# A reciprocal square root of six columns: one power on GpSimd in steps up to 13, Newton on VectorE after them

## The edit

The tile `nhalf`, until now a scratch of Newton, is set to -0.5 once by GpSimd. In the steps -1 to 13 GpSimd waits for the step's variances and writes `root` = `var` ** `nhalf`, six columns of 128 partitions. VectorE signals the variances, runs the same fillers without Newton between them, and then waits for the root. From step 14 on Newton runs on VectorE as before, with its counter starting at step 14.

```diff
+        POOLED = COUNT_STEPS
...
+            pool.memset(nhalf[:, :], -0.5).then_inc(s["half_made"], 1)
...
+            pool.wait_ge(s["half_made"], 1)
+            for i in range(FIRST + 1, POOLED):
+                pool.wait_ge(s["ms_ready"], i + 3)
+                some(pool, s["rb_in_psum"], i - 2)
+                nc.gpsimd.tensor_tensor(root[:, :], var[:, :], nhalf[:, :], ALU.pow).then_inc(s["root_ready"], 1)
...
                 fillers += [sort_found] * min(NEWTON_LINKS - len(fillers), max(0, sort_to - sort_n[0]))
-                if on(i, -1) or on(i, 2) or on(i, 4):
+                if FIRST < i < POOLED:
+                    last.then_inc(s["ms_ready"], 1)
+                    for filler in fillers:
+                        filler()
+                    dve.wait_ge(s["root_ready"], i + 2)
+                elif on(i, -1) or on(i, 2) or on(i, 4):
                     link("ms_ready", i + 3, last)
                     if peeled:
                         some(dve, s["rb_in_psum"], i - 2)
-                    rsqrt("newton", var[:, :], root[:, :], nhalf[:, :], newt[:, :], i + 1, fillers).then_inc(s["root_ready"], 1)
+                    rsqrt("newton", var[:, :], root[:, :], nhalf[:, :], newt[:, :], i - POOLED, fillers).then_inc(s["root_ready"], 1)
                     dve.wait_ge(s["root_ready"], i + 2)
```

More of the change, by code:

```diff
@@ L327, in build @@
                  "setup_chain", "be2_ready", "b2_ready", "idx_out", "edge_chain", "gate_chain", "comb_chain", "ln1_stats", "ln1_mv", "ln2_stats",
-                 "ln2_mv", "ms_ready", "newton", "root_ready", "rb_in_psum", "rb_ready", "gate_newton", "agg_in",
+                 "ln2_mv", "ms_ready", "newton", "root_ready", "half_made", "rb_in_psum", "rb_ready", "gate_newton", "agg_in",
                  "gates_e", "gates_exp", "gates_ready", "hh_in_psum", "hh_ready", "eo_in_psum", "eo_used",
```

## The program it belongs to

```python
def _layernorm(x, axis=-1, eps=1e-05):
    m = jnp.mean(x, axis=axis, keepdims=True)
    v = jnp.var(x, axis=axis, keepdims=True)
    return (x - m) / jnp.sqrt(v + eps)
def _rmsnorm(h, w, eps=RMS_EPS):
    var = jnp.mean(jnp.square(h), axis=-1, keepdims=True)
    return h * jax.lax.rsqrt(var + eps) * w

# graph layer
agg = epsilon * x + jnp.einsum('bnm,bmd->bnd', adjacency, x)      # x is layernormed
h = jax.nn.silu(_rmsnorm(jnp.einsum('bnd,dh->bnh', agg, W1) + b1, rms_weight))
out = jnp.einsum('bnh,hd->bnd', h, W2) + b2
# second layer, on _layernorm(x + out)
e = leaky_relu(a_src[src] + a_dst[dst])                           # per edge, then a softmax by dst
agg = jax.ops.segment_sum(h[src] * alpha[:, :, None], dst, num_segments=M)
scores = _layernorm(agg, ln_gamma, ln_beta) ...                   # top 2 of 4 experts
out = out + g[..., None] * (gelu(x @ W1[ei] + b1[ei]) @ W2[ei] + b2[ei])
```

## Where the time went without the edit

| | |
|---|---|
| time, median of three | 1101.53 us |
| the profiled execution: time, span | 1100.97 us, 1099.2 us |
| VectorE (DVE) busy | 896.2 us, 82% |
| TensorE (PE) busy | 766.0 us, 70% |
| GpSimd (POOL) busy | 580.9 us, 53% |
| ScalarE (ACT) busy | 418.9 us, 38% |
| stretch 125 to 165 us (steps 4 to 7): DVE, PE, ACT busy; clock | 38.69, 34.53, 31.72 of 40 us; 0.83 |
| stretch 165 to 205 us (steps 8 to 10): DVE, PE, ACT busy; clock | 35.53, 33.85, 30.29 of 40 us; 0.83 |
| stretch 260 to 420 us (later steps): DVE, PE, ACT, POOL busy; clock | 135.01, 134.79, 54.60, 116.85 of 160 us; 0.96 |

### Profiler output for the unedited kernel

How to read it: one execution, slowest core, us unless ns; L and a number is a source line. 1 busy time by engine, 2 the same in 40 slices (tenths; PEclk the granted TensorE clock), 3 DMA queues, 4 the chain that set the end, 5 groups by cost and what they waited for, 6 DMA issues and landing times. The chain is left out here.

```text
span 1099.2 us, 15947 instructions
## 1 busy us (share of the span) xinstructions
PE 766.0 (70%) x4636; PEld 628.1 (57%) x4636; DVE 896.2 (82%) x3028; ACT 418.9 (38%) x1036; POOL 580.9 (53%) x529
## 2 busy tenths in 40 slices
PE   0103888889998977969999999999996303444323
PEld 0102677767777766857888888888884202131123
DVE  7998998977888878999799940588887688988388
ACT  1008777763333334534555555100001212426223
POOL 2000000007777760067777777888888777787400
PEclk9999888889999987989999999755555555566656
DMA  7000111112222112122222220000000112334401
GB/s 247 4 15 15 39 47 31 47 40 51 60 59 52 32 9 27 58 66 48 87 67 71 83 66 9 8 7 7 6 7 8 42 14 58 104 111 135 111 20 39
DMA packets 72794, 55.14 MB, mean 50 GB/s; under 512 B 32534, under 2 KB 65433, under 8 KB 72732
## 3 DMA queue, kind: packets, MB, share of 16 engines
q1 hardware_dynamic: 56204, 48.72, 14.1%
q0 software_dynamic: 16384, 5.54, 6.0%
q10 hardware_dynamic: 144, 0.20, 0.0%
HBM read 36.65 MB, written 17.76 MB: 49 GB/s over the span
## 5 line engine op out<-in xcount | busy, mean ns | idle before, releaser
L564 POOL DMA_INDIRECT sb_arena<-table,sb_arena x384 | 445.9, 1161 | 171.0 <-issue 116.8
L548 POOL DMA_INDIRECT sb_late<-lists,sb_window_at x128 | 128.0, 1000 | 279.7 <-DMA lists<-sb_arena 238.0
L744 PE MATMUL ps_four<-sb_late 128*128 128x64 bf16 x1064 | 137.6, 301 | 3.6 <-DVE sb_late L1398 0.8
L1396 DVE TENSOR_TENSOR sb_late<-sb_far_lo,sb_iota_lo 128x1792 bf16<-128x1792 bf16 x76 | 83.0, 1092 | 69.2 <-PE ps_four L744 66.8
L744 PEld LDWEIGHTS ps_four<-sb_late 128*128 128x128 bf16 x1064 | 122.6, 143 | 18.4 <-DVE sb_late L1398 16.3
L717 PE MATMUL ps_four<-sb_we,sb_arena 128*128 128x128 f32 x1024 | 131.3, 281 | 0.0
L717 PEld LDWEIGHTS ps_four<-sb_we,sb_arena 128*128 128x128 f32 x1024 | 119.1, 191 | 14.5 <-issue 14.5
L709 PE MATMUL ps_H<-sb_x2nT,sb_we 128*128 (+1 forms) x512 | 125.2, 390 | 1.6 <-DVE sb_be_parts L1177 1.6
L932 ACT ACTIVATE sb_arena<-ps_H,sb_be_c 128x256 f32<-128x256 f32 x256 | 107.3, 471 | 31.0 <-PE ps_H L709 29.3
L709 PEld LDWEIGHTS ps_H<-sb_x2nT,sb_we 128*128 128x128 f32 x512 | 95.7, 197 | 13.0 <-DVE sb_be_parts L1177 1.8
L864 ACT ACTIVATE sb_arena<-sb_arena,sb_owner_mid 128x368 f32<-128x368 f32 x128 | 76.6, 598 | 52.5 <-DVE sb_arena L1140 49.6
(11 more groups left out here) (278 smaller groups left out, 1391.2 us busy)
## 6 DMA issues: line engine op xcount, KB each, us to landing
outputs<-sb_arena SPq DMA_DIRECT2D x24, 512.0 KB, 2.7
sb_arena<-outputs SPq DMA_DIRECT2D x12, 1024.0 KB, 6.7
sb_arena<-in_adj SPq DMA_DIRECT2D x32, 256.0 KB, 2.9
sb_arena<-table,sb_arena POOLq DMA_INDIRECT x384, 2.8
sb_x2nT<-in_L_ffn_edge_index SPq DMA_DIRECT2D x8, 512.0 KB, 7.5
sb_xs<-in_x SPq DMA_DIRECT2D x32, 128.0 KB, 2.5
out_x<-sb_xs SPq DMA_DIRECT2D x12, 256.0 KB, 2.6
sb_late<-lists,sb_window_at POOLq DMA_INDIRECT x128
```

What stands on the lines that cost most here:

```text
L548: pool.indirect_dma_start(bk.bitcast(i32)[:, p * WINDOW:(p + 1) * WINDOW], None, lists, bass.IndirectOffsetOnAxis(ap=window_at[:, p:p + 1] ...
L564: pool.indirect_dma_start(rows[:, g, c, o, :], None, table[0:M, :], bass.IndirectOffsetOnAxis(ap=idxT[:, at:at + 1], axis=0), bounds_check ...
L744: last = nc.tensor.matmul(ps_F, hot_lo[k][:, :, c], hot_hi[k][:, :, c], start=(first and c == 0), stop=(end and c == FB - 1))
L1396: V.tensor_tensor(hot_lo[k], far_lo[:, bass.ds(b * FB, FB)].unsqueeze(1).to_broadcast([P, P, FB]), iota_lo[:, :, :], ALU.is_equal)
```

## A guess before measuring

VectorE was taken to bound the sorting steps, beside a TensorE-ScalarE loop slowed at the lower clock. Gains of 4, 1.6, 0 and 1.4 us were counted as 7 us: 1094.5 us, range 1087 to 1099.5.

## Measured

The kernel needs nearly the same time, 0.40% less.

The changed kernel takes 1095.87 us (median of 7 runs, 1094.86 to 1098.46) against 1101.56 us (7 runs, 1099.60 to 1102.04): a ratio of 0.9960, 95% interval 0.9946 to 0.9974, or 5.7 us less. The profiled execution took 1094.86 us, with a span of 1093.1 us; it is the fastest of the seven, so the trace shows somewhat more gain than the medians.

A forecast was written before the change was run, and what follows sets the result against it.

The forecast's parts named there:

- The queue gets about 0.8 us shorter: Sorting steps: VectorE gains about 0.8 us a step, at head and tail; Newton between sort instructions is free.
- The power hides on GpSimd: Sorting steps: GpSimd's power stays hidden if it lasts no longer than some 3.5 us; GpSimd idles until step 14.
- The danger named in the prediction: Power with two semaphore hops takes 4.5 us, 15 steps each grow about 0.5 us, kernel 1108 us; slower 0.08.
- Step -1 gives 1.4 us: Step ahead of the sorting: 2.5 us of bare Newton wait becomes one power, counted as 1.4 us gained.
- Steps 0 to 3 pass the gain on in full: First sorting steps, where VectorE sets the pace: counted in full, 4 us together with step 12.
- Steps 4 to 7 at half, 8 to 11 at nothing, 12 in full: Later sorting steps: 4 to 7 counted 1.6 us, 8 to 11 nothing, 12 in full within 4 us shared with 0 to 3.
- a second loop: TensorE to ScalarE and back: at TensorE's lower clock the next L628 begins 10.35 us later, whatever VectorE does.
- The gain arrives at the end: Behind the sorting steps: the GpSimd gather chain has fixed length and starts earlier by the gain, 7 us.

## Looking back

### Why the prediction came out right, and where its sum did not

The prediction was 7 us less, 1094.5 us; measured were 5.7 us less, 1095.87. The main cause is shown: VectorE's queue became 0.84 us shorter in a sorting step, because twelve small Newton instructions left it. A little under half of that reached the end: by an estimate 14 such steps and 0.89 us in the one ahead of them make 12.7 us. With the Newton instructions put back on VectorE, writing tiles that nobody reads while the root in use still came from GpSimd, the kernel took 1.0001 of the time before (0.9992 to 1.0010). So it is the room in VectorE's queue that pays, and not the earlier root. The rest was absorbed where other engines set the pace. That the total came within 1.4 us of the forecast is in part luck: up to step 3 it counted 4.6 us where the trace has 3.7, over steps 4 to 13 it counted 2.4 where the trace has 3.5, and 3.2 of these 3.5 come from one exceptionally long step of the kernel before.

- *The queue gets about 0.8 us shorter, since Newton is free among the sort instructions.* Right: 0.64 us ahead of the first maximum, nothing (2.42 and 2.41 us) in the sorting part, 0.19 us at the tail. The twelve instructions of that step lasted 0.13 to 0.17 us each, 1.85 us together; 0.84 us was what their absence gave. In step 13, which has only two sort instructions, it was 1.44 us (3.44 before, 2.00 after), but other engines set the pace of that step.
- *The power hides on GpSimd if it lasts no longer than 3.5 us.* Right, with 1.33 us. Two powers in a row still hid in the steps with six sort instructions; they showed for 2.11 us in the step ahead of the sorting and for 0.81 us in the last sorting step, which has two. The danger named in the prediction, a power of 4.5 us, did not arise.
- *Step -1 gives 1.4 us.* Mis-sized: it gave 0.89. Four short fillers are over after 0.8 us, and VectorE waited another 0.81 us for the power.
- *Steps 0 to 3 pass the gain on in full, 0.8 us each.* Steps 0, 1 and 2 gave 0.78, 0.93 and 1.04 us; step 3 gave 0.09, because VectorE then waited 0.91 us for ScalarE's copy of the root row. In sum 2.8 us instead of 3.2.
- *Steps 4 to 7 at half, 8 to 11 at nothing, 12 in full: 2.4 us.* Only the sum over a stretch comes out near; step by step this failed. Over steps 4 to 13 the traces show 3.53 us, made of two large pieces (3.2 us in step 7, 1.5 us in step 11), 0.76 us in step 4 and four losses of about 0.5 us in steps 5, 6, 12 and 13. Steps 4 to 7 gave 2.9 us instead of 1.6, steps 8 to 11 gave 1.7 instead of nothing, and step 12, counted in full, lost. What was missed is that the slow matmuls do not belong to particular steps. With VectorE quicker the slow stretches fell into other steps. From step 4 on the changed kernel's steps 4, 7 and 11, with a granted clock of 1.00, took 9.12 to 9.14 us, and the other seven, with a mean clock of 0.83 to 0.85, took 10.49 to 10.69. Before, the steps with a clock of 0.97 and 0.98 (5 and 12) took 9.97 and 9.98 us, and those below took 9.90 to 10.66 us, but for step 7, where the clock was 0.74: it took 12.32 us, and that step gave the largest piece.
- *In the slow steps VectorE's gain is lost to a second loop.* Right as a mechanism, and the experiments place a part of it more exactly, in ScalarE's queue. ScalarE counts keys in eight passes a step, and two of them stood ahead of the copies that TensorE waits for. With these two moved out of the way, most steps took 9.97 us without the change and 9.50 with it, and the kernels 1097.93 and 1092.04 us. There ScalarE's own queue had become the limit. With that queue lightened too (six counting passes a step instead of eight), most steps took 9.98 and 9.13 us. The change then gave 6.0 us over steps 4 to 13 instead of 3.5, a lead of 8.3 us instead of 7.3 behind the sorting steps, and 12.1 us by the medians (1119.14 and 1107.01 us, both with about 20 us of postponed passes in step 14), though only 5.2 us between the ends of the two traces. Not all of the loss is ScalarE's: a step with a mean clock of 0.83 to 0.86 still took 10.06 to 10.11 us in both of these kernels.
- *The gain arrives at the end.* Nearly: a lead of 7.26 us behind the sorting steps was 7.01 us at the first row gather and 6.1 us at the end. The 384 gathers took 0.83 us longer from first to last (1.164 against 1.161 us each on average).

The Trainium skill, page "VectorE: DVE Perf Modes", section "Rules for kernel authors", advises for chained VectorE instructions to reduce their number and not their semaphores. This case agrees only in part: fewer instructions gave 0.84 us a step, but those that stood between the sort instructions gave nothing when they went (2.42 and 2.41 us from the first maximum to the third).

TensorE's clock, as the rows show it: in the kernel before, eight matmuls of 256 columns took 1.97 us with a granted clock of 1.00 (212.89 to 214.86 us), the higher level of 2.4 GHz, and 3.76 us with 0.50 (158.35 to 162.11 us), the lower of 1.2 GHz. The Trainium skill, page "TensorE: Matmul & The Clock Gate", section "What's actually happening", has the same two levels and ties them to how busy TensorE has lately been. These traces bear out the levels; on the cause they do not decide. When ScalarE's passes were moved in the kernel before, the mean clock from 125 to 225 us rose from 0.85 to 0.93 while TensorE's busy time fell from 85.58 to 82.59 us, but a matmul also lasts longer at the lower level. What decides at which moment a single slow stretch begins was not settled by any run.

### What to carry to other kernels

A short instruction that sat between two dependent longer ones was free here (2.42 us with, 2.41 without). The price of an instruction is the time by which the queue gets shorter without it, read between the same two neighbours, and not its duration. Before work is taken off a nearly full engine, list the loops that run beside it with their lengths, here 9.97 us on VectorE, 10.65 us through TensorE and ScalarE at the lower clock and 9.50 us on ScalarE behind that: the gain per step is at most the distance to the next one, and more of it comes when that is loosened as well (6.0 us over ten steps instead of 3.5). Where a clock changes in stretches that do not follow the steps, forecast the sum over many steps and leave single steps out.

### What the runs showed of the hardware

A power of 128 x 6 float elements by a constant tile takes GpSimd 1.32 to 1.36 us, and two in a row start 1.29 to 1.35 us apart; from the start of VectorE's last variance to the power's start it was 0.23 us (205.34 to 205.57). The power beside VectorE cost VectorE nothing: with both at work the stretch from the first Newton instruction to the root's use took 4.44 us against 4.43 with Newton alone. VectorE's Newton instructions lasted 0.13 to 0.17 us in the sorting step, and the Newton chain of twelve took 2.48 us in step -1 with four fillers inside it. From that step's variance to the root's use it was 2.7 us with Newton and 1.73 us with the power: GpSimd was quicker by a third in latency as well.

Near the start of the pipeline (98.36 us) eight matmuls of 256 columns took 3.78 us in the changed kernel while the recorded granted clock was 1.00. The recorded clock does not account for that length, and no run shows what does.

Executions of the changed kernel spread over 3.6 us (1094.86 to 1098.46), those of the kernel before over 2.4 us in the same comparison. The part behind the first row gather was 629.3 to 632.1 us long in all eight traces, so in these traces it holds at most 2.8 us of the differences.
